# Grouped attention: keys and values issued one unit later, directly ahead of the shift's transposes

## The edit

For sample s the keys and values of sample s + 3 are no longer issued on TensorE after unit 2, in front of unit 3, but after unit 3, in front of `turn_shifts(s + 1)`. ScalarE's and VectorE's lists are unchanged, and so are the buffers and the waits. `turn_shifts(s + 1)` waits, as before, for `kv_sb` to reach sample s + 3, that is, until ScalarE has copied the keys and values out of `front`.

```diff
                     if i == 2:
                         if here(s):
                             weigh(s, 0)
+                    if i == 3:
                         if ahead:
                             keys_values(s + LEAD)
-                    if i == 3 and s + 1 < B:
-                        turn_shifts(s + 1)
+                        if s + 1 < B:
+                            turn_shifts(s + 1)
```

## What the kernel has to compute

```python
D_MODEL, N_HEADS, N_KV, HEAD_DIM, D_LAT = (128, 8, 2, 128, 32)
q = (x @ wq).reshape(Bq, Tq, N_KV, N_REP, HEAD_DIM)
k_lat = (x @ wk_down).reshape(Bq, Tq, N_KV, D_LAT)
v_lat = (x @ wv_down).reshape(Bq, Tq, N_KV, D_LAT)
k = jnp.einsum('bkhl,ld->bkhd', k_lat, wk_up)
v = jnp.einsum('bkhl,ld->bkhd', v_lat, wv_up)
scores = jnp.einsum('bqhrd,bkhd->bhrqk', q, k) * scale
scores = jnp.where(causal, scores, jnp.finfo(scores.dtype).min)
probs = jax.nn.softmax(scores, axis=-1)
y = jnp.einsum('bhrqk,bkhd->bqhrd', probs, v)
return y.reshape(Bq, Tq, N_HEADS * HEAD_DIM) @ wo
...
x = x + _L1_attn_b_ref(_layernorm(x, axis=-1), ...)
```

## Where the time went without the edit

| | us |
|---|---|
| median of 3 runs | 2371.95 (2369.05 to 2372.87) |
| profiled execution, its own time | 2375.42 |
| its span in the profile | 2373.6 |
| TensorE busy in the span | 1824.0 (77%) |
| VectorE busy | 1514.8 (64%) |
| ScalarE busy | 1069.1 (45%) |
| stretch 2000 to 2100 us (grouped attention): TensorE, VectorE, ScalarE busy | 93.54, 71.60, 53.06 |
| granted TensorE clock in that stretch | 1.00 of full speed |

### Its profile

How to read it: one execution, slowest core, us unless ns; L and a number is a source line. 1 busy time by engine, 2 the same in 40 slices (tenths; PEclk the granted TensorE clock), 3 DMA queues, 4 the chain that set the end, 5 groups by cost and what they waited for, 6 DMA issues and landing times. The chain is left out here.

```text
span 2373.6 us, 43359 instructions
## 1 busy us (share of the span) xinstructions
PE 1824.0 (77%) x15377; PEld 1237.1 (52%) x15377; DVE 1514.8 (64%) x3266; ACT 1069.1 (45%) x1931; POOL 140.6 (6%) x232
## 2 busy tenths in 40 slices
PE   2399996666657888566662897789896999999796
PEld 1144443455544665355442554357664667676574
DVE  3555554899976888699995333432572677777675
ACT  0288886545443231354541101211672555555385
POOL 0000000000002333000000002411000000000000
PEclk9999998878878999788885899965895999999998
DMA  4000000000000000000004005920000000000002
GB/s 168 7 2 2 2 2 1 0 0 0 0 1 1 1 1 1 1 0 0 0 0 142 0 0 179 300 87 0 0 0 1 2 2 2 2 2 2 2 0 71
DMA packets 53124, 58.35 MB, mean 25 GB/s; under 512 B 1280, under 2 KB 50688, under 8 KB 52736
## 3 DMA queue, kind: packets, MB, share of 16 engines
q1 hardware_dynamic: 50880, 52.30, 7.1%
q10 hardware_dynamic: 2112, 4.19, 0.5%
HBM read 47.71 MB, written 8.78 MB: 24 GB/s over the span
## 5 line engine op out<-in xcount | busy, mean ns | idle before, releaser
L422 ACT ACTIVATE spike_w<-banks 128x1024 f32<-128x1024 f32 x256 | 244.7, 1025 | 45.5 <-PE banks L457 44.4
L744 PE MATMUL banks<-weights,fp_xq 128*128 128x128 f32 x128 | 35.7, 434 | 190.5 <-DVE fp_xq L550 190.5
L151 DVE BATCH_NORM_STATS2 st<-x (+1 forms) x640 | 140.0, 281 | 33.9 <-DMA x<-scratch 16.6
L1732 DVE TENSOR_REDUCE gqa_nmx<-banks 128x2 f32<-128x256 f32 x128 | 54.3, 424 | 149.3 <-PE banks L1921 149.3
L1812 ACT ACTIVATE gqa_pr<-banks 128x768 f32<-128x768 f32 x128 | 103.7, 810 | 93.4 <-PE banks L1932 88.6
L471 PE MATMUL banks<-spike_w,spike_vp 128*32 128x256 f32 x2048 | 138.1, 388 | 3.1 <-ACT spike_w L422 1.4
L1271 PE MATMUL banks<-taps_w,hyena_xnT 128*128 128x384 f32 x384 | 131.6, 494 | 0.0
L752 PE MATMUL banks<-wguT,fp_xqT 128*128 128x352 f32 x256 | 125.9, 581 | 7.2 <-DVEq L645 3.8
L744 PEld LDWEIGHTS banks<-weights,fp_xq 128*128 128x128 f32 x128 | 22.9, 217 | 198.2 <-DVE fp_xq L550 198.2
L1746 DVE RECIPROCAL gqa_total<-gqa_total 128x128 f32<-128x128 f32 x128 | 119.9, 941 | 7.7 <-ACT gqa_total L1818 7.7
L1531 DVE SCALAR_TENSOR_TENSOR ternary_hl<-banks,ternary_hr 128x512 fp32r<-128x512 f32 x128 | 86.1, 691 | 52.6 <-ACT ternary_hr L1569 52.6
(11 more groups left out here) (260 smaller groups left out, 4531.5 us busy)
## 6 DMA issues: line engine op xcount, KB each, us to landing
hyena_toep<-filters SPq DMA_DIRECT2D x64, 512.0 KB, 5.5
raw_weights<-in_wr SPq DMA_DIRECT2D x1, 4596.0 KB, 13.4
x<-in_x SPq DMA_DIRECT2D x4, 1024.0 KB, 15.3
scratch<-x SPq DMA_DIRECT2D x4, 1024.0 KB, 9.9
out<-x SPq DMA_DIRECT2D x1, 4096.0 KB, 15.9
weights<-in_wf SPq DMA_DIRECT2D x1, 1032.5 KB, 15.5
filters<-filter_h SPq DMA_DIRECT2D x1, 384.0 KB, 2.4
x<-scratch ACTq DMA_DIRECT2D x4, 0.5 KB, 10.6
```

The costliest lines, as they stand in the source:

```text
L151: dve.bn_stats(self.st[:, k * 2 + u, half, :], self.x[:, k * 2 + u, half, :])
L422: act.activation(w[:, u % RING, 2 * half:2 * half + 2, :, :].rearrange("p g m n -> p (g m n)"), banks_of(u, half).rearrange("p a n -> p (a ...
```

## Measured

The edit cost 1.9% of the run time.

| | before | after |
|---|---|---|
| median, us | 2371.49 | 2415.19 (2414.61 to 2417.69) |
| ratio to before | | 1.0188, 95% interval 1.0176 to 1.0200 |
| span of the profiled execution, us | 2373.6 | 2412.8 |
| granted TensorE clock, 1900 to 2200 us | 1.00 | 0.97 |

What follows compares the result with a forecast made beforehand. TensorE was taken to bind grouped attention. A stall of 2.3 to 2.4 us less 0.93 won gave 1.3 to 1.45 us a sample, about 38 us over 29 samples: 2410 us, range 2400 to 2422.

Steps and rivals of the forecast that it cites:

- Slower, by ScalarE's order: Between unit 3 and the next sample's unit 0, ScalarE's fixed task order delays the shift's copy; slower, chance 0.94.
- The gain: Keys and values, no longer ahead of unit 3 on TensorE, let unit 3 start 0.93 us sooner each sample.
- The stall: From unit 3's end to the next unit 0's probability half: 3.7 to 3.83 us, 2.3 to 2.4 us later.
- The clock: TensorE's clock was expected to stay at full speed, each 100 us being still mostly matmul work.
- The other side: Keys and values fill the 0.88 us gap before unit 0; 29 samples save up to 26 us, 2346 us; faster 0.03.
- The rival cause: Rival in follow-up runs: TensorE's 0.67 us wait at the shared front bank costs; another bank gives 19 us less, 2396 us.

## Looking back

### Why the prediction came out right, and where its steps missed

The main cause of the 43.7 us: the shifted keys and values put ScalarE's whole list (copy of keys and values, normalisation, exponential of unit 3, copy of the shift) between unit 3 and unit 0 of the next sample on TensorE. In the traces that makes 27 samples 1.17 us longer, 14.18 against 13.01 us, and two without a normalisation 0.41 us, 32 us in all. The rest is TensorE's clock, which the new waits made fall for some 3 us at a time. With nothing but the normalisation moved to the end of ScalarE's list, the kernel went from 2415.19 to 2379.57 us and the clock no longer fell; with unit 3's exponential and the copy of the shift ahead in ScalarE's list, the transposes ahead of the keys and values and in another bank, and the keys and values still behind unit 3, it ran in 2344.02 us.

- **Slower, by ScalarE's order.** The prediction said that ScalarE serves the keys and values first, so that the exponential and the shift's copy end too late for unit 0. The trace after shows it: TensorE waits 1.21 us for the shift's copy, and ScalarE runs 2.33 us without a pause up to then. The direction and the mechanism held.
- **The gain.** The prediction took 0.93 us a sample off the way to unit 3. That held: from unit 2's first product to unit 3's it was 3.83 us before (2042.04 to 2045.87) and 2.90 us after (2047.21 to 2050.11).
- **The stall was over-sized.** It was put at 3.7 to 3.83 us from unit 3's end to unit 0's second half, 2.3 to 2.4 us more than before. It measured 3.52 us, 2.08 us more. The four ScalarE tasks took 2.33 us, not the 2.58 us read before: the exponential had then waited for unit 3's products, and from the normalisation's start to the exponential's it was 1.01 us, against 0.77 us after. The prediction allowed 0.13 us for this wait. The hand-over from ScalarE to TensorE took 0.06, not 0.12 us; before, TensorE had not waited for that copy, and the 0.12 us lay in its own order. Less the 0.93 us won, that is 1.15 us, and a sample lost 1.17 us, so nothing was won back behind unit 0, as predicted. Predicted were 1.3 to 1.45 us a sample, 38 us in all; it came to 32.
- **The clock was missed.** The prediction expected full speed, since most of each 100 us is matmul work. In the trace the granted clock fell to 1.2 GHz seven times right behind the waits of 0.67 and 1.21 us, for about 3 us of busy work, and each made its sample 1.6 us longer: 11 us. An eighth fall near the end of the stage cost 1.6 us more. With the waits filled by unused matmuls the clock stayed at 2.4 GHz in those samples, none of them was longer than 14.18 us, and the kernel took 2405.86 us, 9 us less. The Trainium skill, TensorE: Matmul & The Clock Gate, section "A second HAM failure mode: psum-queue depth-cycling", tells of a kernel in which short idle times between groups of matmuls let the clock swing between its two levels; the trace after agrees, with 0.50 and 1.00 granted inside one sample.
- **The sum.** The two misses have opposite signs: 6 us too much for the stall, and the clock left out, 9 us by the run with the waits filled and 13 us by the eight falls in the trace. That 2410 us came within 5 us of 2415.19 is in part luck, not because each step was exact.
- **The other side.** A gain of up to 26 us was named, if ScalarE were not in the way. With ScalarE's list turned round and the transposes ahead of the keys and values in another bank, the kernel took 2344.02 us, 26 us less than before, 12.12 us a sample. The gap of 0.88 us in front of unit 0, where TensorE had waited for VectorE's maxima, was really there to be filled.
- **The rival cause.** TensorE's new wait of 0.67 us for the shared front bank looks like 19.5 us of loss in the list of waits. With the transposes in another bank and nothing else changed it vanished, and the kernel took 2416.44 us (2415.19 with it): the time moved whole into the wait for the shift, 53.2 us where 33.3 and 19.5 had stood.

What stays open: with only the normalisation moved, a sample still takes 13.42 us, 0.41 more than before. There the transposes, behind the copy of the keys and values, end at 2047.73 us and the copy of the shift begins at 2047.84, 0.69 us after the exponential, as close as in the other runs; so the trace points to ScalarE's list, but no run parted the two. Nor does any run show which of the three changes in the fastest kernel its gain needs, or why the clock fell in seven samples and not in the others.

### What to carry to other kernels

Work moved into a gap of one engine moves its consumer on the next engine too: follow that engine's list in order, up to the first task which the gap's end needs, and turn that list round along with the move. A wait that shows microseconds in a profile is worth them only if nothing behind it waits for a later event. Waits of 1 to 2 us, which here came once a sample, can also take TensorE's clock, so look at the granted clock in windows of a few microseconds, and not at its mean over a stage.

### What the runs showed of the hardware

In the changed kernel TensorE's granted clock fell to 1.2 GHz with no idle stretch longer than 1.21 us: 0.67 and 1.21 us, with 0.54 us of matmuls between them, once a sample, and seven of 29 samples were hit, 44 to 58 us from one to the next. With one wait of 1.9 us a sample (the transposes in another bank) eight were hit; with 0.67 and 0.45 us none was, nor with the one wait of 0.88 us of the kernel before, nor with matmuls in the waits. While the clock is low, eight products of 128x256 (L1944) that take 0.64 us together take 1.08 us:

```profile
2040.96 1.08 PE L1944 MATMUL banks<-gqa_pr,gqa_kv 128*32 128x256 f32 x8
...
2056.35 0.64 PE L1944 MATMUL banks<-gqa_pr,gqa_kv 128*32 128x256 f32 x8
```
